# Moving one DMA wait, two key copies, a table load and two VectorE operations in a decoder layer

## The edit

Five edits of order and place; no arithmetic is changed. TensorE's wait for `wo` moves from before the first step into the first `project`. The copies of the last two groups of 16-row keys of sequences 2 and 3 go from VectorE (behind the minima of step 1) to ScalarE (at the head of step 1, with a semaphore of their own). ScalarE runs a one-column exponential before `latent(1)`, which loads the table of that function there. VectorE's `rest_of_qw` goes ahead of `rest_of_qa(1)`, and `heads_scaled` ahead of the step's first `rope_queries`. In the cross-attention loop VectorE's residual addition goes ahead of the second `turned_out`.

```diff
--- before.py
+++ after.py
@@ -70,7 +70,7 @@
 
 SEMS = """x_in0 x_in1 attn_in wo_in id_in tab_in wkn_in wv_in const_in ctx_in qw_in fold_in gate_in expert_in 
 ln_chain ln_var ln_std ln_xn xt_mm xt_out
-qw_hi qw_lo proj_mm kn_mm kn_out0 kn_out1 kc_out kpe_cos kpe_out qa_hi qa_lo v_mm v_out v_zero pad_zero
+qw_hi qw_lo proj_mm kn_mm kn_out0 kn_out1 kn_out2 kc_out kpe_cos kpe_out qa_hi qa_lo v_mm v_out v_zero pad_zero
 ctx_chain ctx_rope kvt_mm kvt_out
 q_mm q_nope_mm q_nope q_rot_mul q_rot_add s_mm s_max s_exp s_rcp inv_mm o_raw p_mm p_out pv_mm o_out wo_mm x2_out
 fu_mm fu_out fv_mm fv_out fa_mm fa_out ff_mm ff_out fat_mm fat_out
@@ -414,6 +414,8 @@
             def project(b, dst):
 
                 pe.wait_ge(s["o_out"], 2 * b + 2)
+                if b == 0:
+                    pe.wait_ge(s["wo_in"], 16)
                 for q in range(2):
                     for grp in range(2):
                         mm = nc.tensor.matmul(dst[:, q * D:(q + 1) * D], oT[:, grp, q * P:(q + 1) * P],
@@ -427,7 +429,6 @@
                     pe.wait_ge(s["qw_lo"], 2)
                 if g == 8:
                     pe.wait_ge(s["kpe_out"], 2)
-                    pe.wait_ge(s["kn_out1"], 6)
                 nope_scores(b, u)
                 rotary_scores(b, 2 * u)
                 rotary_scores(b, 2 * u + 1)
@@ -454,7 +455,7 @@
                     pe.wait_ge(s["v_out"], 8)
                     keys_nope(1, 0, (4, 5))
                 if g == 1:
-                    pe.wait_ge(s["kn_out1"], 6)
+                    pe.wait_ge(s["kn_out2"], 2)
                 if g >= 1:
                     turn(2 * g - 2)
                 if more:
@@ -484,7 +485,6 @@
             values_made(0)
             pe.wait_ge(s["qa_lo"], 2)
             pe.wait_ge(s["kpe_cos"], 4)
-            pe.wait_ge(s["wo_in"], 16)
             for b in range(B):
                 for u in range(4):
                     self_step(b, u)
@@ -932,13 +932,10 @@
                 maxima(2 * u + 1, n + 1)
                 if u == 2 and b > 0:
                     residual(b, bank[7][:, :])
-                if g == 1:
-                    for i in range(2):
-                        keys_nope_out(1, 2 + i, 4 + i, 8)
+                if u % 2 == 1 and g > 1:
+                    heads_scaled((g - 3) // 2)
                 if more:
                     rope_queries(after_next, n + 2)
-                if u % 2 == 1 and g > 1:
-                    heads_scaled((g - 3) // 2)
                 if more:
                     rope_queries(after_next + 1, n + 3)
                 if g == 0:
@@ -949,8 +946,8 @@
             keys_cos(1)
             rope_queries(1, 1)
             keys_sin(1)
+            rest_of_qw(QW // 2, QW)
             rest_of_qa(1)
-            rest_of_qw(QW // 2, QW)
             dve.wait_ge(s["qw_lo"], 2)
             for b in range(B):
                 for u in range(4):
@@ -1017,11 +1014,11 @@
                 turned_out(b, u, 0)
                 maxima(b, 2 * u + 1, 1)
                 scaled(b, 2 * u)
-                turned_out(b, u, 1)
                 if u == 2 and (not isinstance(b, int) or b > 0):
                     dve.wait_ge(s["co_mm"], b)
                     rows = x_sb[:, bass.ds(b * 2 * D - 2 * D, 2 * D)]
                     nc.vector.tensor_tensor(rows, rows, bank[7][:, :], ALU.add).then_inc(s["x3_out"], 1)
+                turned_out(b, u, 1)
                 scaled(b, 2 * u + 1)
 
             for u in range(4):
@@ -1259,6 +1256,7 @@
             act.wait_ge(s["kn_mm"], 2)
             for u, src in ((0, 1), (1, 7)):
                 nc.scalar.copy(k_nope(0, u), bank[src][:, :]).then_inc(s["kn_out0"], 1)
+            nc.scalar.activation(act_warm[:, 6:7], cf[:, C_E:C_E + 1], ACT.Exp)
             latent(1)
 
 
@@ -1291,6 +1289,10 @@
                 n, g = HP * b + 2 * u, 4 * b + u
                 older = not isinstance(b, int) or b > 0
                 turned = lambda j: turned_out((2 * u - 2 + j) % HP, n - 2 + j, 2 * b - 1 + (1, 1, 1, 2)[u] - (u == 0))
+                if isinstance(b, int) and g == 1:
+                    act.wait_ge(s["kn_mm"], 8)
+                    for i in range(2):
+                        nc.scalar.copy(k_nope(1, 2 + i), bank[4 + i][:, :]).then_inc(s["kn_out2"], 1)
                 exponentials(2 * u, n, 0)
                 exponentials(2 * u, n, 1)
                 if isinstance(b, int) and g == 0:
```

## The program it belongs to

```python
# self-attention, 16 heads: 16 plain and 64 rotary dimensions each
q = (ln(x) @ Wqa @ Wqb).reshape(b, n, 16, 80)
ckv = ln(x) @ Wkva                       # 64 latent columns, 64 rotary key columns
kv = (ckv[..., :64] @ Wkvb).reshape(b, n, 16, 32)
k_nope, v = kv[..., :16], kv[..., 16:]
scores = (q_nope @ k_nope.T + rope(q_pe) @ rope(k_pe).T) / sqrt(80)   # causal mask
x = x + (softmax(scores) @ v).reshape(b, n, 256) @ Wo
# cross-attention (16 heads, rotary latent context), then 8 experts of 512, top 2
x = x + cross_attention(ln(x), ctx)
x = x + routed_moe(ln(x))
```

## The kernel as it stood

| | us |
|---|---|
| median of 3 runs (lowest, highest) | 471.75 (469.96, 473.35) |
| the profiled execution: its time | 472.01 |
| the profiled execution: its span in the trace | 470.2 |
| TensorE matmul busy in the span | 424.8 (90%) |
| VectorE busy | 312.2 (66%) |
| ScalarE busy | 282.0 (60%) |
| GpSimd busy | 88.0 (19%) |

### One profiled run, no edit

How to read it: one execution, slowest core, us unless ns; L and a number is a source line. 1 busy time by engine, 2 the same in 40 slices (tenths; PEclk the granted TensorE clock), 3 DMA queues, 4 the chain that set the end, 5 groups by cost and what they waited for, 6 DMA issues and landing times.

```text
span 470.2 us, 9839 instructions
## 1 busy us (share of the span) xinstructions
PE 424.8 (90%) x3144; PEld 325.8 (69%) x3145; DVE 312.2 (66%) x927; ACT 282.0 (60%) x830; POOL 88.0 (19%) x98
## 2 busy tenths in 40 slices
PE   8939799999998998899899989989978999999991
PEld 6416667768776766677777867867736888888870
DVE  4734667776765666888478468657587777767750
ACT  2624689788877455777368367544516666666540
POOL 3521122122211000000000000000021454545532
PEclk9977899999999999999999999999889999999997
DMA  7980000000000039920000000000300323332321
GB/s 267 421 356 3 1 1 2 2 1 2 1 1 3 1 137 431 426 82 0 1 23 1 1 22 1 1 22 2 112 16 21 58 45 48 53 56 45 56 35 22
DMA packets 10949, 32.69 MB, mean 70 GB/s; under 512 B 1440, under 2 KB 6944, under 8 KB 9376
## 3 DMA queue, kind: packets, MB, share of 16 engines
q1 hardware_dynamic: 7072, 26.95, 14.5%
q0 software_dynamic: 3840, 5.25, 6.8%
HBM read 27.21 MB, written 4.98 MB: 68 GB/s over the span
## 4 chain that ended last, share of the span: by engine, by line
PE 73%; DVE 9%; DMA 7%; ACT 6%; issue 3%; POOL 0%; ACTq 0%; DVEq 0%; SPq 0%; POOLq 0%
PE bank L735 11%; PE bank L755 7%; PE bank L607 6%; PE bank L617 6%; PE bank L596 6%; PE bank L584 6%; PE bank L575 5%; PE bank L378 4%; DMA xn<-in_wo 4%; PE bank L388 4%; PE bank L370 3%; ACT cp L1365 2%; PE bank L400 2%; PE bank L744 2%; ACT cp L1275 2%
## 5 line engine op out<-in xcount | busy, mean ns | idle before, releaser
L1275 ACT ACTIVATE cp<-cp,s_neg 128x128 f32<-128x128 f32 (+1 forms) x128 | 56.9, 450 | 29.4 <-DVE s_neg L915 29.4
L1365 ACT ACTIVATE cp<-bank,s_neg 128x256 f32<-128x256 f32 x128 | 60.4, 496 | 23.2 <-DVE s_neg L990 23.2
L1153 DVE TENSOR_TENSOR w_part<-moe_w,w_part 128x1024 fp32r<-128x1024 f32 x40 | 48.8, 1221 | 26.3 <-ACT w_part L1435 25.5
L735 PE MATMUL bank<-w_part,xgT 128*128 128x512 f32 x240 | 60.3, 399 | 0.9 <-DVE xgT L1167 0.9
L915 DVE CUSTOM_DVE_ANT_0 cp<-bank,cf 128x128 f32<-128x128 f32 (+1 forms) x128 | 37.0, 353 | 25.4 <-PE bank L378 25.2
L735 PEld LDWEIGHTS bank<-w_part,xgT 128*128 128x128 f32 x240 | 43.6, 188 | 9.8 <-DVE xgT L1167 1.2
L1435 ACT CAST w_part<-moe_w 128x1024 fp32r x40 | 41.6, 1042 | 13.3 <-issue 11.3
L990 DVE TENSOR_REDUCE s_neg<-bank 128x2 f32<-128x512 f32 x64 | 41.0, 683 | 9.9 <-PE bank L584 9.4
L1519 POOL TENSOR_TENSOR q_sb<-q_sb,work 128x256 f32<-128x256 f32 x32 | 23.1, 728 | 96.2 <-DVE work L889 96.1
L1562 POOL DMA_INDIRECT out<-y_sb,put_row x20 | 31.7, 1585 | 38.8 <-DVE y_sb L1174 32.8
L755 PE MATMUL bank<-moe_w,hT 128*128 x160 | 37.9, 380 | 0.8 <-ACT hT L1453 0.8
(11 more groups left out here) (204 smaller groups left out, 850.0 us busy)
## 6 DMA issues: line engine op xcount, KB each, us to landing
moe_w<-in_moe SPq DMA_DIRECT2D x8, 1536.0 KB, 18.9
wq<-in_wq SPq DMA_DIRECT2D x1, 2048.0 KB, 15.8
woT<-in_woT SPq DMA_DIRECT2D x1, 2048.0 KB, 21.4
cp<-in_wq_all SPq DMA_DIRECT2D x1, 1280.0 KB, 8.6
x_sb<-in_x SPq DMA_DIRECT2D x4, 256.0 KB, 4.9
wkcq_a<-in_wkcq_a SPq DMA_DIRECT2D x1, 1024.0 KB, 11.7
out<-x_sb SPq DMA_DIRECT2D x4, 256.0 KB, 2.2
xn_dram<-xn SPq DMA_DIRECT2D x4, 256.0 KB, 2.9
```

The source lines that it names most:

```text
L735: mm = nc.tensor.matmul(bank[5 * j + i][:, :], xgT[:, px, k, :], w_part[:, j, pw, cols], start=k == n == 0, stop=k == KC - 1 and n == 2)
L1153: nc.vector.tensor_tensor(w_part[:, j, 1, cols], moe_w[:, bass.ds(e, 1), cols].rearrange("p a n -> p (a n)"), w_part[:, j, 0, cols].bitcas ...
L1275: mm = nc.scalar.activation(p_sb[:, pair % 4, i, blk], p_sb[:, pair % 4, i, blk], ACT.Exp, bias=s_neg[:, pair, k:k + 1], scale=-1.0, accum ...
L1365: mm = nc.scalar.activation(cp[:, pair % 4, i, q * N:(q + 1) * N], bank[2 * (pair % 2) + i][:, q * N:(q + 1) * N], ACT.Exp, bias=s_neg[:, ...
```

## On the chip

Faster: a run takes 2.5% less time than it did.

The changed kernel takes 460.19 us (median of 4 runs, 458.17 to 461.74) against 471.06 us of the kernel before beside it (4 runs, 469.96 to 473.35): ratio 0.9753, 95% interval 0.9713 to 0.9793, which is 9.8 to 13.5 us less. Ratios are of fast runs; one run of the kernel before among those beside the last two experiments (478.32 us) was slow and is left out of them. The profiled execution took 461.74 us with a span of 459.9 us; TensorE's busy time is 425.6 us, as before, so what went was idle time.

What follows compares the result with a forecast made beforehand. TensorE, 90% busy, bounds the kernel, but the change acts first on an early wait for one transfer. Start 7.1, clock 2.1, keys 1.6, scaling and residual 0.5 sum to 11.3 us less: 460.5 us, range 457 to 465 us.

Steps and rivals of the forecast that it cites:

- The start: Before the first self-attention step: first scores wait on low latent queries, not output weights, starting about 28.0 us; 7.1 us less.
- The clock: From 35 to 40 us, 4.88 us of TensorE work at granted clock 0.50 shrinks by about 2.1 us.
- the clock does not fall without the idle: Condition for the 2.1 us: without TensorE's 7.54 us idle before the first scores, the granted clock stays up.
- The way to a slower kernel: Thin early steps all at the lower clock: some 15 us more, about 476 us; slower by over 1%: 0.02.
- The keys on ScalarE: Two key copies on VectorE hold TensorE 2.37 us; idle ScalarE copies once keys are made; 1.6 us less.
- the price of the slip: ScalarE's own exponentials slip behind the key copies; 1.6 us counted of the 2.37 us wait.
- Scaling and residual: Heads scaled ahead of a rope return at most 1.7 us, earlier residual 1.4; each delays another operation; together 0.5 us.
- the cap on the earlier residual: The earlier residual addition in cross-attention can return at most 1.4 us, and delays another operation.
- The table load: The load falls into idle time of ScalarE and counts nothing.

Runs made afterwards that it cites:

- the last two experiments: The changed kernel with three products of zeros in each of two TensorE gaps, 458.19 us; and the changed kernel once more, unaltered, 460.19 us.

## Looking back

### Why the prediction came out right, and where its terms did not

The main cause is shown by running the parts: of 11 to 12 us, moving TensorE's wait for the output weights brings 8.5 us alone (463.63 against 472.18 us), the earlier residual of the cross-attention 4.4 us alone (467.77 us), and the two together give 460.19 us, the changed kernel's own median. The total that was forecast, 11.3 us less and 460.5 us, came true, but that it came so close is luck: of its four terms the one for the keys was 1.4 us too high and the one for the residual some 3.5 us too low, and they offset each other in part.

**The start (7.1 us forecast): right.** The forecast read that all engines stood for one transfer that nothing needed for six of the 16 self-attention steps, and that the first scores would hang on the low part of the queries instead. TensorE's first score product moved from 35.12 to 28.24 us, 6.9 us, released by that operation, and no later wait for the weights appeared.

**The clock (2.1 us forecast): true only on the average.** The step "the clock does not fall without the idle" failed: without the 7.54 us of idle time it fell all the same. With the wait alone moved, the granted clock was 1.00 until 44 us and then 0.51 for 7 us, after TensorE had waited 2.37 us at a turn (the products that transpose the exponentiated scores). In one execution of the changed kernel the mean clock was 0.57 from 34 to 42 us and again from 48 to 52 us; in another, with the same waits of TensorE ahead of these stretches, it was 1.00 from 28 to 60 us, and the same three steps of work, from step 0's scores to step 3's, took 22.5 instead of 26.6 us.

Nor was the idle time the only place: the kernel before reads 0.57 from 30 to 42 us and 0.66 from 50 to 55 us, and takes 25.8 us for these steps. By the medians about 1.6 us remain for this term, 8.5 us for the wait alone less 6.9 us of start; the interval of that run, 7.1 to 10.4 us, allows 0.2 to 3.5 us, and that the clock alone brings them is not shown. The way to a slower kernel that the forecast held unlikely, the lower clock through all early steps and about 476 us, did not come: the execution in which the clock fell twice took 461.74 us. The Trainium skill, "TensorE: Matmul & The Clock Gate", in its part on the clock gate, gives the clock two states, 1.2 GHz after idleness and 2.4 GHz after sustained work, and calls the change from one to the other at a kernel's start "run-variable". The trace agrees on the two states: the windows read 0.50 or 1.00 except where a change lies inside them; and here the change varies in the middle of a kernel too, with 0.57 and 1.00 from 34 to 42 us in two executions of one program.

**The keys on ScalarE (1.6 us forecast): wrong, 0.2 us.** The step that failed is the price of the slip: the forecast had ScalarE, idle just then, take the copies while its own exponentials come later, and took about 0.8 us off the 2.37 us for that. ScalarE does start them at once, but its exponentials and the copy of the first turned scores stand behind them. TensorE's wait of 2.37 us for VectorE's copies at the first turn of the step became 0.30 us for ScalarE's copies there, and 2.00 us at the second turn for its copy of the scores turned first. From the last key products to the second turn it is 5.58 us (38.87 to 44.45 us) in an execution of the changed kernel at full clock, against 5.81 us (38.18 to 43.99 us), at full clock as well, in the kernel with the wait for the weights alone moved, where the copies are on VectorE. ScalarE's work was the limit just behind the wait that was removed.

**Scaling and residual (0.5 us forecast together): mis-sized, about 4 us.** The step that failed is the cap on the earlier residual: the forecast put it at 1.4 us at most and docked that for the operation that it delays. TensorE's wait for that addition was counted in a stretch that ended before two of its three occurrences: it is 1.38 us in each of three sequences, 4.1 us, and with the addition alone moved the kernel took 467.77 instead of 472.18 us, 4.4 us less (1.8 to 5.7). And nothing was to be docked: in the changed kernel VectorE is idle 5.9 us ahead of the addition, and the copy behind it ends without holding TensorE. The scaling of heads ahead of a rope (the rotation of queries) shows no gain in the trace: TensorE's waits for it in self-attention (1.7 us in six) went, its waits for ScalarE's copies of turned scores rose from 4.6 to 5.6 us over the same steps, and two steps last 13.3 us as before; it was not run alone.

**The table load (nothing forecast): right.** It took 1.28 us and filled an idle stretch of ScalarE of 1.66 us. The Trainium skill, "ScalarE: Activation LUTs", under what a table load costs, gives 1283 ns and a drain of about 1380 ns beside it; the trace agrees on the load, and shows no drain: the copy before ended at 19.64 us, the load ran from 19.66 to 20.94 us, and the exponential began at 20.95 us.

### What to carry to other kernels

A wait placed at the head of a loop holds back all behind it on its engine; put it at the first use, and look at what its release time was against that use. When a wait is to be priced, count it over the whole stage that repeats it, and then look one instruction further: on an engine that has idle time ahead of an operation, moving that operation forward was free (the residual), while work given to an engine whose next results are awaited moved the wait along with it (the keys).

### What the runs showed of the hardware

The granted clock of the same instructions differs from execution to execution: 0.972 to 0.984 as the mean of the changed kernel's first four runs, with spans of 459.9 and 456.4 us at the two ends. So a difference of some 3 us between two single traces of this kernel need not come from an edit. Small products of zeros put into two gaps of TensorE went with a clock of 1.00 from 28 to 60 us in both kernels that had them, and, three in each gap, with four runs within 0.9 us (mean clock 0.982 to 0.988); but one of two executions without them kept 1.00 as well. Each such product, 256 columns in float32, took about 0.44 us, so seven and eight of them overran gaps of 1.62 and 2.00 us (461.88 us, against 458.19 us with three and three).
